# Attention and expert layer on one core: projection stage rotated over four PSUM banks, bf16 splits straight from PSUM, first score maxima among the later projections

**Profile.** One profiled execution on the slowest core, in us unless ns is written; L12 is line 12 of the kernel. 1 busy time (PEld: TensorE's weight loads), 2 busy tenths in 40 slices (PEclk: granted clock), 3 DMA queues, 4 the chain that ended last, 5 costly groups with the idle time before them and its releaser, 6 DMA issues. The chain is left out here.

```text
span 565.7 us, 9491 instructions
## 1 busy us (share of the span) xinstructions
PE 502.6 (89%) x2297; PEld 261.0 (46%) x2298; DVE 405.3 (72%) x973; ACT 228.4 (40%) x477; POOL 120.3 (21%) x134
## 2 busy tenths in 40 slices
PE   5688478999999999999998999979999999999930
PEld 2444212222332233223345555557777777777720
DVE  5888899899989988998545947235655656556516
ACT  2233104767656666675641342122332332332310
POOL 2133570001100100000000077602222222222210
PEclk9889858999999999999989999999999999999975
DMA  7569820234322222220005994312122122122139
GB/s 254 159 204 254 224 100 2 67 84 93 87 68 67 67 65 65 65 67 1 2 2 187 388 343 157 120 39 57 57 61 70 56 65 66 56 71 60 48 122 351
DMA packets 45804, 61.78 MB, mean 109 GB/s; under 512 B 9225, under 2 KB 38898, under 8 KB 45778
## 3 DMA queue, kind: packets, MB, share of 16 engines
q1 hardware_dynamic: 42370, 52.09, 32.5%
q0 software_dynamic: 3408, 9.38, 4.4%
HBM read 41.56 MB, written 19.76 MB: 108 GB/s over the span
## 5 line engine op out<-in xcount | busy, mean ns | idle before, releaser
L672 ACT ACTIVATE arena<-ps 128x512 f32<-128x512 f32 x256 | 135.4, 601 | 101.4 <-PE ps L1408 100.2
L884 DVE TENSOR_REDUCE nmax<-ps 128x1 f32<-128x512 f32 x256 | 161.3, 672 | 14.3 <-PE ps L1331 14.0
L1331 PE MATMUL ps<-arena 112*128 112x512 bf16 x256 | 101.3, 403 | 9.6 <-DVE nmax L884 8.6
L1526 PE MATMUL ps<-arena,work 128*128 x312 | 105.3, 461 | 0.0
L1408 PE MATMUL ps<-arena 114*128 114x512 bf16 x256 | 96.7, 388 | 3.7 <-ACT arena L672 2.5
L1355 PE MATMUL ps<-arena 128*32 128x512 f32 x512 | 69.1, 611 | 1.0 <-DVE tA L906 1.0
L612 POOL DMA_INDIRECT results<-work,token x39 | 37.4, 959 | 142.0 <-DVE work L1227 142.0
L1526 PEld LDWEIGHTS ps<-arena,work 128*128 128x128 f32 x312 | 54.7, 190 | 20.9 <-issue 2.5
L1408 PEld LDWEIGHTS ps<-arena 114*128 114x128 bf16 x256 | 24.7, 98 | 81.8 <-ACT arena L672 49.5
L1543 PE MATMUL ps<-arena,work 128*128 (+1 forms) x234 | 57.0, 379 | 0.7 <-ACT work L751 0.7
L1543 PEld LDWEIGHTS ps<-arena,work 128*128 128x128 f32 (+1 forms) x234 | 44.5, 190 | 13.1 <-issue 1.0
(11 more groups left out here) (158 smaller groups left out, 549.9 us busy)
## 6 DMA issues: line engine op xcount, KB each, us to landing
arena<-q_parts SPq DMA_DIRECT2D x32, 192.0 KB, 3.8
arena<-k_parts SPq DMA_DIRECT2D x32, 192.0 KB, 4.0
arena<-in_L_ffn_w SPq DMA_DIRECT2D x16, 352.0 KB
work<-slot_rows SPq DMA_DIRECT2D x39, 130.0 KB, 2.2
arena<-results SPq DMA_DIRECT2D x8, 512.0 KB, 7.0
arena<-in_L_ffn_b SPq DMA_DIRECT2D x2, 1408.0 KB
xres<-in_x SPq DMA_DIRECT2D x4, 512.0 KB, 7.8
work<-in_ctx SPq DMA_DIRECT2D x4, 512.0 KB, 6.9
```

Of the source, the lines that this page charges most:

```text
L672: act.activation(probs[:, GH * (t % 2) + j, :], ps[:, BS2 + S2_BANK[n], :], ACT.Exp).then_inc(s_exp, 1)
L884: dve.tensor_reduce(nmax[:, par, u:u + 1], ps[:, BR + bank, :], AX_X, ALU.max, negate=True).then_inc(s_rc, 1)
L1331: pe.matmul(ps[:, BR + bank, :], q_st[0:SR, slot_, j, P * c:P * c + P], k_st[0:SR, slot_, j, :], start=True, stop=True).then_inc(s_rp, 1)
L1526: ins = pe.matmul(ps[:, 1 + 2 * par + half, 0:F], xbT[:, par, k, :], w13_sb[:, ex, k, F * half:F * half + F], start=(k == 0), stop=(k == K ...
```

**Starting point.**

| | before |
|---|---|
| median of 3 | 569.43 us (569.42 to 572.45) |
| profiled execution | 567.44 us, span 565.7 us |
| PE busy | 502.6 us, 89% |
| DVE busy | 405.3 us, 72% |
| ACT busy | 228.4 us, 40% |
| POOL busy | 120.3 us, 21% |
| first product with maxima (L1408) | starts at 89.57 us |

**Computes.**

```python
def _attention(q, k, v, Wq, bq, Wo, bo):        # q = layernorm(x), k = v = ctx_1024
    def proj(x):
        y = jnp.einsum('bsd,de->bse', x, Wq) + bq
        return y.reshape(B, S, NUM_HEADS, D_K).transpose(0, 2, 1, 3)
    qh, kh, vh = (proj(q), proj(k), proj(v))     # k and v are the same projection
    scores = jnp.einsum('bhsd,bhtd->bhst', qh, kh) / math.sqrt(D_K)
    attn = jax.nn.softmax(scores, axis=-1)
    out = jnp.einsum('bhst,bhtd->bhsd', attn, vh)
    ...
    return jnp.einsum('bsd,de->bse', out, Wo) + bo
...
x = x + attention(layernorm(x), ctx_1024, ctx_1024, ...)
x = x + ffn(layernorm(x), ...)
```

**Patch.** Projections use PSUM banks 4 to 7 in two alternating pairs, leaving banks 0 to 3 to the ring of the maxima. The first bf16 part is written by ScalarE from PSUM; ScalarE makes the middle part too. DVE makes both remainders (the queries' one from PSUM), and GpSimd takes no part in the splits but sets the constant ones that DVE set before. The scale of the scores moves from the queries' evacuation into the exp. Batches 0 and 1 are projected first; the projections and splits of batches 2 and 3 are placed among the maxima scores of the first two groups. SyncE's order of transfers is as before.

```diff
+        PREP = ["ctx", "k", "tok", "q", "v"] + ["ctx", "tok", "k", "q", "v"] * (B - 1)
+        def prep_bank(b, kind):
+            return 4 + 2 * ((5 * b + PREP[5 * b:5 * b + 5].index(kind)) % 2)
+        def prep_free(eng, b, kind):
+            n = 5 * b + PREP[5 * b:5 * b + 5].index(kind) - 2
+            if n >= 0:
+                left, of = PREP[n], n // 5
+                if left == "ctx":
+                    eng.wait_ge(s_cT, KC * (of + 1))
+                if left == "tok":
+                    eng.wait_ge(s_xT, KC * (of + 1))
+                if left == "k":
+                    eng.wait_ge(s_kh, KC * (of + 1))
+                if left == "q":
+                    eng.wait_ge(s_qr, KC * (of + 1))
+                if left == "v":
+                    eng.wait_ge(s_v, 2 * (of + 1))
...
@@ gpsimd
-                pool.wait_ge(s_kc, 2 * b + 1)
-                pool.wait_ge(s_vp, 2 * b + 4)
-                pool.tensor_tensor(kf[:, :, :], kf[:, :, :], kparts[b % 2][:, 0, :, :], ALU.subtract).then_inc(s_kr, 1)
-                pool.wait_ge(s_kc, 2 * b + 2)
-                pool.tensor_tensor(kparts[b % 2][:, 2, :, :], kf[:, :, :], kparts[b % 2][:, 1, :, :],
-                                   ALU.subtract).then_inc(s_ks, 1)
...
+            pool.memset(k_ones, BF16_PAIR_OF_ONES).then_inc(s_ones, 1)
+            for r in range(2):
+                pool.memset(v_grp[:, r, :, :, DK:32], 1.0).then_inc(s_ones, 1)
...
@@ scalar
                 for c in range(KC):
+                    act.wait_ge(s_kp, KC * b + c + 1)
+                    act.activation(kf[:, c, :], ps[:, prep_bank(b, "k") + c, :], ACT.Identity,
+                                   bias=bq_sb[:, c:c + 1]).then_inc(s_kf, 1)
+                    act.activation(kparts[b % 2][:, 0, c, :], ps[:, prep_bank(b, "k") + c, :], ACT.Identity,
+                                   bias=bq_sb[:, c:c + 1]).then_inc(s_kh, 1)
...
-                    act.activation(qf[:, c, :], ps[:, 4 + c, :], ACT.Identity, bias=bqs_sb[:, c:c + 1],
-                                   scale=SCALE).then_inc(s_qf, 1)
+                    act.activation(qparts[b % 2][:, 0, c, :], ps[:, prep_bank(b, "q") + c, :], ACT.Identity,
+                                   bias=bq_sb[:, c:c + 1]).then_inc(s_qh, 1)
+            def k_middle(b):
+                act.wait_ge(s_kr, b + 1)
+                act.activation(kparts[b % 2][:, 1, :, :], kf[:, :, :], ACT.Copy).then_inc(s_km, 1)
+            def q_middle(b):
+                act.wait_ge(s_qr, KC * (b + 1))
+                act.activation(qparts[b % 2][:, 1, :, :], qf[:, :, :], ACT.Copy).then_inc(s_qm, 1)
...
+            for b in range(1, B):
+                ctx_evac(b)
+                tokens_evac(b)
+                k_evac(b)
+                q_evac(b)
+                q_middle(b)
+                k_middle(b)
...
-                                       ACT.Exp).then_inc(s_exp, 1)
+                                       ACT.Exp, scale=SCALE).then_inc(s_exp, 1)
...
@@ vector
+            def q_rest(b):
+                qp = qparts[b % 2]
+                for c in range(KC):
+                    dve.wait_ge(s_qh, KC * b + c + 1)
+                    if b:
+                        dve.wait_ge(s_qs, b)
+                    dve.scalar_tensor_tensor(qf[:, c, :], ps[:, prep_bank(b, "q") + c, :], bq_sb[:, c:c + 1], qp[:, 0, c, :],
+                                             ALU.add, ALU.subtract).then_inc(s_qr, 1)
+            def k_rest(b):
+                dve.wait_ge(s_vp, 2 * b + 2)
+                dve.wait_ge(s_kh, KC * (b + 1))
+                dve.tensor_tensor(kf[:, :, :], kf[:, :, :], kparts[b % 2][:, 0, :, :], ALU.subtract).then_inc(s_kr, 1)
+            def v_rows(b):
+                for half in range(2):
+                    dve.wait_ge(s_vp, 2 * b + half + 1)
+                    dve.tensor_copy(v_all[:, TB * b + 2 * half:TB * b + 2 * half + 2, :, :, :].rearrange(
+                        "p j g d h -> p (j g d h)"), ps[:, prep_bank(b, "v") + half, :]).then_inc(s_v, 1)
+            def q_last(b):
+                dve.wait_ge(s_qm, b + 1)
+                dve.tensor_tensor(qparts[b % 2][:, 2, :, :], qf[:, :, :], qparts[b % 2][:, 1, :, :],
+                                  ALU.subtract).then_inc(s_qs, 1)
+            def k_last(b):
+                dve.wait_ge(s_km, b + 1)
+                dve.tensor_tensor(kparts[b % 2][:, 2, :, :], kf[:, :, :], kparts[b % 2][:, 1, :, :],
+                                  ALU.subtract).then_inc(s_ks, 1)
...
+            split(0)
+            norm_apply(LN_X1, TB * 2, TB * 2)
+            split(1)
+            norm_apply(LN_X1, TB * 3, TB * 3)
...
-            for n in range(2):
-                for u in range(GH * TB):
...
+            for n in range(2):
+                first_scores(n, 0, 10)
+                q_rest(2 + n)
+                first_scores(n, 10, 16)
+                k_rest(2 + n)
+                v_rows(2 + n)
+                q_last(2 + n)
+                k_last(2 + n)
                 if n == 0:
                     max_first(0, GH * TB)
                     max_second(0, A0)
...
@@ tensor
+            ctx_transpose(0)
+            pe.wait_ge(s_wq, 16)
+            k_product(0)
+            tokens_transpose(0)
+            q_product(0)
+            v_transpose(0)
+            ctx_transpose(1)
+            tokens_transpose(1)
+            k_product(1)
+            q_product(1)
+            v_transpose(1)
...
+            for n in range(2):
+                ctx_transpose(2 + n)
+                pe.wait_ge(s_st[n], 16 * 6)
+                first_scores(n, 0, 3)
+                tokens_transpose(2 + n)
+                first_scores(n, 3, 6)
+                k_product(2 + n)
+                first_scores(n, 6, 10)
+                q_product(2 + n)
+                first_scores(n, 10, 13)
+                v_transpose(2 + n)
+                first_scores(n, 13, 16)
                 if n == 0:
                     maxima(GH * TB, (GH * TB) % RING, 0)
+            prep_free(pe, B - 1, "v")
+            pe.wait_ge(s_v, 2 * B)
+            pe.wait_ge(s_ones, 3)
```

More of the change, by code:

```diff
@@ L72, in xattn_moe_kernel @@
         bq_sb = sb("bq_sb", [P, KC])
-        bqs_sb = sb("bqs_sb", [P, KC])
         wo_sb = sb("wo_sb", [P, NG // 2, D])
@@ L212, in xattn_moe_kernel @@
         s_dve = sem("s_dve")
-        s_act = sem("s_act")
         s_pool = sem("s_pool")
@@ L224, in xattn_moe_kernel @@
         s_kf = sem("s_kf")
-        s_qf = sem("s_qf")
+        s_kh = sem("s_kh")
+        s_qh = sem("s_qh")
         s_vp = sem("s_vp")
         s_v = sem("s_v")
-        s_kc = sem("s_kc")
         s_kr = sem("s_kr")
+        s_qr = sem("s_qr")
+        s_km = sem("s_km")
+        s_qm = sem("s_qm")
         s_ks = sem("s_ks")
@@ L366, in load @@
                 if n:
-                    sp.wait_ge(s_cTp, 2 * (b - 1))
+                    sp.wait_ge(s_cTp, KC * (b - 1))
                 sp.dma_start(cst[:, r, :, :], ctx_v[b]).then_inc(s_c[r], 16)
@@ L401, in parts_out @@
                 for ready, parts, dram, s in ((s_ks, kparts[r], k_dram, s_kd[r]), (s_qs, qparts[r], q_dram, s_qd[r])):
-                    sp.wait_ge(ready, b + 2)
+                    sp.wait_ge(ready, b + 1)
                     sp.dma_start(dram[b].rearrange("(n g) d (h s) -> (g d h) n s", g=NG // KC, s=S),
@@ L552, in _ @@
                       allow_small_or_imprecise_dtypes=True).then_inc(s_const, 1)
-            pool.sem_inc(s_ks, 1)
-            def split(b):
-                pool.wait_ge(s_kc, 2 * b + 1)
-                pool.wait_ge(s_vp, 2 * b + 4)
-                pool.tensor_tensor(kf[:, :, :], kf[:, :, :], kparts[b % 2][:, 0, :, :], ALU.subtract).then_inc(s_kr, 1)
-                pool.wait_ge(s_kc, 2 * b + 2)
-                pool.tensor_tensor(kparts[b % 2][:, 2, :, :], kf[:, :, :], kparts[b % 2][:, 1, :, :],
-                                   ALU.subtract).then_inc(s_ks, 1)
-            for b in range(B):
-                split(b)
+            pool.wait_ge(s_const, 12)
+            pool.memset(k_ones, BF16_PAIR_OF_ONES).then_inc(s_ones, 1)
+            pool.wait_ge(s_ones, 1)
+            for r in range(2):
+                pool.memset(v_grp[:, r, :, :, DK:32], 1.0).then_inc(s_ones, 1)
             def v_group(b, g):
@@ L573, in v_group @@
                                  v_all[:, TB * b:TB * b + TB, g, :, :].rearrange("p j d h -> p j h d")).then_inc(s_vg, 1)
-            pool.wait_ge(s_v, 2 + 2 * B)
+            pool.wait_ge(s_v, 2 * B)
             for i in range(2):
@@ L618, in _ @@
         def _(act):
-            for s, n in ((s_cT, 2), (s_xT, 2), (s_kf, 2), (s_qf, 2), (s_exp, 4), (s_gT, 2),
-                         (s_xbe, 1), (s_h, 2), (s_hT, 1)):
+            for s, n in ((s_exp, 4), (s_gT, 2), (s_xbe, 1), (s_h, 2), (s_hT, 1)):
                 act.sem_inc(s, n)
             act.wait_ge(s_bq, 16)
-            act.activation(bqs_sb[:, :], bq_sb[:, :], ACT.Copy, scale=SCALE).then_inc(s_act, 1)
             def ctx_evac(b):
```

(132 more changed lines are left out.)

**Outcome.** Change in run time: +2.0%.

The changed kernel takes 580.23 us (median of 4; 579.54 to 580.94) against 569.42 us before (median of 4; 568.64 to 572.45), a ratio of 1.0197 with a 95% interval of 1.0163 to 1.0232: slower, clear of the noise, by about 2% (the interval lies on both sides of 2%). The forecast was 573.5 us, with a range of 565 to 580.

What follows compares the result with a forecast made beforehand. DVE was taken to set when the attention steps begin, all work behind being the same. Steps start near 95 us instead of 89.6, DVE's missing backlog gives part back: +4 us, 573.5 us, range 565 to 580.

Steps and rivals of the forecast that it cites:

- the sum that led to the start of the steps: Start of attention steps: batch 3's last part at about 87 us, transfers 7 to 8, near 95 instead of 89.6.
- A new wait ends last, SyncE's for batch 3's parts: Before the first maxima row: SyncE sends batch 3's parts and awaits them; 7 to 8 us with two row transfers.
- Batch 0's parts are ready at 27 us, its stacks are loaded at 41, and DVE is done with batch 1 at 42: Before the first reductions: parts ready at 27 us instead of 33, DVE done with batch 1 28 us earlier than 70.
- 21 us for each group of 16 scores with one batch in it: DVE in the first two groups: 9.6 us of reductions, some 6.4 of subtractions and PSUM reads, about 5 of waits.
- DVE enters the steps without a backlog of about 2 us, which gives part back: At the start of the steps: DVE's missing backlog returns part of the later start, leaving +4 us.
- The new splits are a gain as argued: DVE's splits: subtractions at 1.2 us instead of 3.0 beside GpSimd, helping reductions start earlier.
- The strongest way to the other side: Waits inside the groups nearly absent: last part ready at 79 us, steps start at 87, time about 566 us.

**Why the prediction was wrong in size and right in direction.**

The main cause of the 2%: SyncE's queue is in order, and the change puts the end of batch 3's split behind the second group of maxima scores, so that the first row of maxima, ready at 68.9 us, is sent only at 98.95 us, behind batch 3's parts and their landing. PE stands idle for 16.2 us and the first product with maxima starts at 101.71 us instead of 89.57. With the row sent ahead of batch 3's parts, the kernel fell from 580.2 to 574.2 us (ratio to the kernel before 1.0098 instead of 1.0197), and with GpSimd's bias additions also moved out of the first step to 570.6 us (1.002, interval 0.9975 to 1.0064): no loss can be read any more. What is left against the plain order with the same splits (562.8 us, 0.9899) is laid to DVE's idle time between the interleaved scores, which no run took out by itself.

The step that failed is the sum that led to the start of the steps, and with it the time. Its mechanism was right, its sizes were not. It put the start at 95 us (5.4 us later than before) and took 1.4 us back, for +4. Measured were 101.7 us (12.1 later), nothing given back, and +10.8 in the medians. In this sum the reductions started 4.5 us later than forecast, the two groups took 4.1 us more, and the transfers behind them 1.1 more; against that stood 3 us that the sum had too much.

Point by point:

- "A new wait ends last, SyncE's for batch 3's parts": right, and it was the cause. It was sized at 7 to 8 us; from the end of the split (92.5 us) to the first product it measured 9.2 us, 5.0 of them pure waiting for the landing of the query parts and 2.8 from the row's issue to the product. It was 9.2 us in another execution of the changed kernel too.
- "Batch 0's parts are ready at 27 us, its stacks are loaded at 41, and DVE is done with batch 1 at 42": the first score started at 45.9 us and the first reduction at 46.5, 4.5 us late (44.2 in another execution). DVE was indeed done with the split of batch 1 at 41.4 us; the stacks were not there. Batch 0's parts were ready at 29.4 us, 2.4 late, and from there to the first score it took 16.5 us instead of 14. The loads went out from 36.81 us, 6.9 us after the query parts of batch 0 (5.3 before the change), and in the busy stretch from 25 to 60 us a 192 KB stack load landed after a median of 7.9 us, against the 3.8 us that the page has as the median over the whole kernel. In the kernel before it was 7.1 us in the same stretch, so this could have been read there.
- "21 us for each group of 16 scores with one batch in it": 22.4 and 23.7 us. DVE was busy 16.4 us in each, as forecast (16); the idle part was 6.0 and 7.3 us instead of 5. The waits named (the ring dry during a projection, the query product and its copy) are the ones seen, 9.6 us for scores and 3.2 for ScalarE's copies over both groups, and the token transposes among them ran at half clock (eight in 1.91 us instead of 1.04).
- The sum itself was slipshod: 42 + 2 x 21 + 1 is 85, not the "about 87" that was written, and 87 + 8 makes the 95; the split ended at 92.5.
- "DVE enters the steps without a backlog of about 2 us, which gives part back": wrong, nothing came back. The distance to the kernel before is 12.04 us at the first weighted sum and 12.03 us at that of the fifteenth step, since a step takes PE the same time in both. This term should have been nought: of the 12.1 us at the start, the whole is still there at the fifteenth step. The times of these two executions are 13.5 us apart, the medians 10.8.
- What was not foreseen at all: removing the small activation on the bias columns moved the load of the activation table (1.28 us) from the time in which ScalarE waits for input to behind the first transposes at 8.41 us. With that activation put back the kernel took 574.5 us against 579.0 us of the changed one on the same chip (four executions each; the ranges do not touch, the intervals of the ratios do). The way from the first transposes to the first key product shows 1.0 us of that (2.72 us instead of 3.70); what makes up the rest stays open. The traces point to the stretch of transfers behind it, where PE awaited the context of batch 2 for 1.0 us with the early load and 2.0 to 2.4 us in four executions without it.
- The new splits are a gain as argued: with all batches projected ahead of the scores and the rest of the change kept, the kernel took 562.8 us, ratio 0.9899 (0.984 to 0.9958). The subtractions took 1.22 us, and 1.66 us where GpSimd's copies ran beside them, against 3.0 before. The placement alone thus cost 3%.
- The strongest way to the other side (waits nearly absent, 566 us) would have needed groups of 18 us, a little over DVE's busy time of 16.4. They had 6 to 7 us of idle time each.

The Trainium skill, "ScalarE: Activation LUTs", section "What ACT_TABLE_LOAD costs", gives about 1283 ns for the load and about 1380 ns for a drain with it, for every switch to a different set of functions. The trace has 1.28 us for the load, and the next activation started 0.02 us behind its end: no drain is seen at this first load of the kernel.

**What to carry to other kernels.**

When work moves behind other work, follow every in-order queue that waits for its end, the transfer queue first: the message that everything waits for may stand behind it, and moving that one message ahead can be worth more than the overlap. Removing a wait starts a stage earlier beside whatever used to be hidden in that wait, so look at what the other engines were doing in it. Interleaving pays only where the engine that sets the pace stays fed; here DVE had 15.9 us less work and still reached the same point 1.1 us later, at 92.6 us, so the plain order with the cheaper work (562.8 us) was better than the interleaved one.

**What the runs showed of the hardware that was not expected.**

- Two DVE operations on 16 columns, within SBUF, took 1.72 and 1.78 us beside GpSimd's 128x1024 additions, and 0.16 us each with the additions elsewhere: ten times longer. Reductions from PSUM did not stretch (0.6 to 0.7 us).
- After idle stretches PE restarts at half clock. In the changed kernel the granted clock was 0.50 (1.2 GHz) from 90 to 105 us, PE having been idle from 85.6 to 101.7 us, and the first products took 0.63 us instead of 0.38; it was 0.99 from 105 to 110 us and 1.00 (2.4 GHz) behind. It had also been 0.50 from 45 to 50 us, after 6.3 us of waiting for the stacks. The steps of the kernel before also began with products of 0.63 us, and from the first product with maxima to the first weighted sum it took 5.6 us against 5.5 in the changed kernel, so this is no part of the difference between the two.
- Taking 0.2 us of activation away moved a table load of 1.28 us from 1.45 us to 8.41 us, onto the path to the first projection.
- A 192 KB load landed after a median of 7.9 us between 25 and 60 us, where the DMA engines were 89% busy, and after 3.8 us over the whole kernel.
